# Cross-attention and 1-bit FFN on eight cores: the context is split by columns and all early loads go through one queue

### What is the reference?

```python
# per batch: x (512, 512), ctx (512, 256)
query = ctx @ Wq.T + bq                      # (512, 128)
key = ctx @ Wk.T + bk                        # (512, 128)
attention = softmax(query @ key.T, axis=-1)  # (512, 512)
x = x + layernorm(x) @ attention.T
# quant_act: 8 bits, per group of 64; quant_weight: sign(w) * mean(abs(w))
y = quant_act(layernorm(x))
h = silu(y @ quant_weight(w1).T) * (y @ quant_weight(w2).T)
x = x + quant_act(h) @ quant_weight(w3).T
```

### What was edited?

The context is stored and loaded as two halves of 256 columns, each with both feature chunks. K is computed as two halves in two banks, VectorE adds the bias to each by itself, and the order on TensorE becomes K first half, a filler, Q first half, K second half, the first half of energy tile 0, Q second half, the rest of the energies. Tiles 0 and 1 of the energies are computed in two column halves. The loads of the context and of Wq move to SyncE's queue, in the order Wk, first half, Wq, second half, x, transposed x. The fillers write to the bank of the last energy tile.

```diff
--- before.py
+++ after.py
@@ -62,7 +62,7 @@
     x_in = nc.dram_tensor("x_rows", [P, RT, N], F32, kind="ExternalInput").ap()
-    ctx_in = nc.dram_tensor("ctx_t", [CT, P, N], F32, kind="ExternalInput").ap()
+    ctx_in = nc.dram_tensor("ctx_t", [2, P, CT, HALF], F32, kind="ExternalInput").ap()
     xt_in = nc.dram_tensor("x_cols", [P, NT, ROWS], F32, kind="ExternalInput").ap()
@@ -105,7 +105,7 @@
         wqt = sb("wqt", [P, CT, D], at=early)
-        ctxt = sb("ctxt", [P, CT, N], at=early)
+        ctxt = sb("ctxt", [P, 2, CT, HALF], at=early)
         kt = sb("kt", [P, N], at=early)
@@ -144,7 +144,7 @@
         bank = [stack.enter_context(nc.psum_tensor(f"bank{i}", [P, CH], F32)) for i in range(8)]
-        K_BANK, Q_BANK = bank[0], [bank[1], bank[2]]
+        K_BANK, Q_BANK = [bank[0], bank[7]], [bank[1], bank[2]]
         ENERGY_BANK = [bank[3], bank[4], bank[5], bank[6]]
@@ -160,7 +160,7 @@
         wk_loaded, wq_loaded, x_loaded, xt_loaded = (sem(n) for n in ("wk_loaded", "wq_loaded", "x_loaded", "xt_loaded"))
-        ctx_loaded = [sem(f"ctx{c}_loaded") for c in range(CT)]
+        ctx_loaded = [sem(f"ctx{h}_loaded") for h in range(2)]
         raw_loaded = [sem(f"raw{s}_loaded") for s in range(RING)]
@@ -224,7 +224,9 @@
             sp.dma_start(wkb[:], wkb_in).then_inc(wk_loaded, 16)
-            sp.dma_start(ctxt[:, 1, :], ctx_in[1]).then_inc(ctx_loaded[1], 16)
+            sp.dma_start(ctxt[:, 0, :, :], ctx_in[0]).then_inc(ctx_loaded[0], 16)
+            sp.dma_start(wqt[:], wq_in).then_inc(wq_loaded, 16)
+            sp.dma_start(ctxt[:, 1, :, :], ctx_in[1]).then_inc(ctx_loaded[1], 16)
             sp.dma_start(xs[:], x_in).then_inc(x_loaded, 16)
@@ -423,33 +425,49 @@
 
-            pe.wait_ge(warm_ready, 1)
-            keep_warm(WARM, bank[7])
-
-
-            pe.wait_ge(wk_loaded, 16)
-            for c in range(CT):
-                pe.wait_ge(ctx_loaded[c], 16)
-                mm = nc.tensor.matmul(K_BANK[:], wkb[:, c * D:(c + 1) * D], ctxt[:, c, :], start=(c == 0),
-                                      stop=(c == CT - 1))
-                if c == CT - 1:
-                    mm.then_inc(k_done, 1)
-                keep_warm(1, bank[7])
-            pe.wait_ge(wq_loaded, 16)
-            for h in range(2):
+            def keys(h):
+
                 for c in range(CT):
-                    mm = nc.tensor.matmul(Q_BANK[h][:, 0:HALF], wqt[:, c, :], ctxt[:, c, h * HALF:(h + 1) * HALF],
+                    mm = nc.tensor.matmul(K_BANK[h][:, 0:HALF], wkb[:, c * D:(c + 1) * D], ctxt[:, h, c, :],
+                                          start=(c == 0), stop=(c == CT - 1))
+                mm.then_inc(k_done, 1)
+
+            def queries(h):
+
+                for c in range(CT):
+                    mm = nc.tensor.matmul(Q_BANK[h][:, 0:HALF], wqt[:, c, :], ctxt[:, h, c, :],
                                           start=(c == 0), stop=(c == CT - 1))
...
 
-
-            pe.wait_ge(k_ready, 1)
-            for i in range(NT):
+            def energies(i, first, last):
+
                 h, r = divmod(i * P, HALF)
-                if r == 0:
-                    pe.wait_ge(q_ready[h], 1)
-                nc.tensor.matmul(ENERGY_BANK[i][:], qt[:, h, r:r + P], kt[:], start=True,
-                                 stop=True).then_inc(energy_done, 1)
+                pe.wait_ge(q_ready[h], 1)
+                pe.wait_ge(k_ready, last)
+                cols = slice(first * HALF, last * HALF)
+                mm = nc.tensor.matmul(ENERGY_BANK[i][:, cols], qt[:, h, r:r + P], kt[:, cols], start=True, stop=True)
+                if last == 2:
+                    mm.then_inc(energy_done, 1)
+
+            pe.wait_ge(warm_ready, 1)
+            keep_warm(WARM, ENERGY_BANK[3])
+
+
+            pe.wait_ge(wk_loaded, 16)
+            pe.wait_ge(ctx_loaded[0], 16)
+            keys(0)
+            keep_warm(1, ENERGY_BANK[3])
+            pe.wait_ge(wq_loaded, 16)
+            queries(0)
+            pe.wait_ge(ctx_loaded[1], 16)
+            keys(1)
+            energies(0, 0, 1)
+            queries(1)
+            energies(0, 1, 2)
+            energies(1, 0, 1)
+            energies(1, 1, 2)
+            energies(2, 0, 2)
+            energies(3, 0, 2)
 
@@ -585,8 +603,6 @@
 
-            act.dma_start(ctxt[:, 0, :], ctx_in[0]).then_inc(ctx_loaded[0], 16)
-            act.dma_start(wqt[:], wq_in).then_inc(wq_loaded, 16)
             nc.scalar.activation(first_exp[:], warm[:, 0:1], ACT.Exp)._wait_ge(warm_ready, 1).then_inc(table_ready, 1)
@@ -825,7 +841,9 @@
             dve.wait_ge(wk_loaded, 16)
-            nc.vector.tensor_scalar(kt[:], K_BANK[:], wkb[:, CT * D + 1:CT * D + 2], None, ALU.add)._wait_ge(k_done, 1).then_inc(k_ready, 1)
+            for h in range(2):
+                nc.vector.tensor_scalar(kt[:, h * HALF:(h + 1) * HALF], K_BANK[h][:, 0:HALF], wkb[:, CT * D + 1:CT * D + 2], None,
+                                        ALU.add)._wait_ge(k_done, h + 1).then_inc(k_ready, 1)
             dve.wait_ge(x_loaded, 16)
@@ -990,7 +1008,7 @@
             "x_rows": np.ascontiguousarray(rows.reshape(RT, P, N).transpose(1, 0, 2)),
-            "ctx_t": np.ascontiguousarray(ctx[b].T.reshape(CT, P, N)),
+            "ctx_t": np.ascontiguousarray(ctx[b].T.reshape(CT, P, 2, HALF).transpose(2, 1, 0, 3)),
             "x_cols": np.ascontiguousarray(rows.T.reshape(NT, P, ROWS).transpose(1, 0, 2)),
```

### Where does the old version spend its time?

The page is one execution under the profiler, slowest core; times in us unless marked ns, Lnnn a source line. Parts: engine busy times, 40 slices in busy tenths (PEclk is TensorE's granted clock), DMA queues, the critical chain, the costliest instruction groups (busy, mean ns, idle before and its releaser), DMA issues.

```text
span 77.7 us, 1341 instructions; the slowest of 8 cores (77.1 to 77.7 us)
## 1 busy us (share of the span) xinstructions
PE 71.3 (92%) x358; PEld 51.6 (66%) x358; DVE 59.4 (76%) x135; ACT 54.5 (70%) x63; POOL 6.6 (8%) x19
## 2 busy tenths in 40 slices
PE   2994999889999799999999999999999999999960
PEld 2982763479858358765556755676768877888850
DVE  0000458975898999999999998899994979894970
ACT  0700046599999499999999999565999699682000
POOL 4000000991040040000000000000000000000000
DMA  0888999999999999499963858997000000000043
GB/s 0 214 197 291 329 289 304 337 337 325 329 363 363 333 333 329 118 282 274 236 245 59 287 211 244 312 202 299 4 0 8 0 4 0 0 0 0 0 149 121
DMA packets 3174, 15.02 MB, mean 193 GB/s; under 512 B 352, under 2 KB 1120, under 8 KB 1632
## 3 DMA queue, kind: packets, MB, share of 16 engines
q1 hardware_dynamic: 2592, 14.29, 58.6%
q10 hardware_dynamic: 576, 0.66, 2.7%
HBM read 14.42 MB, written 0.52 MB: 192 GB/s over the span
## 4 chain that ended last, share of the span: by engine, by line
PE 69%; ACT 11%; DMA 8%; issue 4%; DVE 4%; SPq 0%; ACTq 0%
PE bank L367 38%; PE bank L398 17%; DMA ctxt<-ctx_t 8%; ACT sign L543 5%; PE bank L382 5%; PE bank L416 2%; PE bank L451 2%; PE bank L441 2%; DVE nmax L656 2%; ACT L603 2%; ACT probs L558 2%; PE bank L433 1%; ACT sign L553 1%; PE bank L346 1%; DVE probs L663 1%
## 5 line engine op out<-in xcount | busy, mean ns | idle before, releaser
L543 ACT ACTIVATE sign<-raw 128x2048 fp32r<-128x2048 f32 x12 | 22.6, 1922 | 0.0
L367 PE MATMUL bank<-sign,in_lo 128*128 128x512 f32 x64 | 19.5, 433 | 0.0
L367 PE MATMUL bank<-sign,in_hi 128*128 128x512 bf16 x64 | 16.8, 388 | 0.6 <-ACT in_hi L566 0.6
L367 PEld LDWEIGHTS bank<-sign,in_lo 128*128 128x128 f32 x64 | 12.0, 188 | 3.7
L367 PEld LDWEIGHTS bank<-sign,in_hi 128*128 128x128 f16 x64 | 5.7, 99 | 7.2 <-issue 2.6
L553 ACT ACTIVATE raw<-raw 128x2048 f32<-128x2048 f32 x5 | 9.6, 1923 | 0.0
L651 DVE TENSOR_REDUCE abs_sums<-raw 128x1 f32<-128x2048 f32 x4 | 9.1, 2277 | 0.0
L585 ACT CAST hid_hi<-bank 128x512 fp32r<-128x512 f32 x8 | 4.7, 591 | 5.6 <-PE bank L382 5.6
L398 PE MATMUL bank<-sign,hid_hi 128*128 128x512 f32 x28 | 7.9, 403 | 0.0
L398 PE MATMUL bank<-sign,hid_lo 128*128 128x512 f32 x28 | 7.7, 402 | 0.0
L424 PE MATMUL bank<-warm 128*128 128x128 f32 x28 | 5.6, 364 | 1.5 <-DVE warm L825 1.5
(11 more groups left out here) (79 smaller groups left out, 100.1 us busy)
## 6 DMA issues: line engine op xcount, KB each, us to landing
raw<-w_t SPq DMA_DIRECT2D x12, 1024.0 KB, 12.5
xs<-x_rows SPq DMA_DIRECT2D x1, 512.0 KB, 7.1
xt<-x_cols SPq DMA_DIRECT2D x1, 512.0 KB, 8.3
ctxt<-ctx_t ACTq DMA_DIRECT2D x1, 256.0 KB, 3.6
ctxt<-ctx_t SPq DMA_DIRECT2D x1, 256.0 KB, 6.0
out<-outs SPq DMA_DIRECT2D x2, 128.0 KB, 1.8
out<-outs ACTq DMA_DIRECT2D x2, 128.0 KB, 1.9
wkb<-wk_b SPq DMA_DIRECT2D x1, 129.0 KB, 3.3
```

What stands on the lines that cost most here:

```text
L367: mm = nc.tensor.matmul(UP_BANK[u][y][:], (in_hi, in_lo)[part][:, t, k, :], upper_halves(signs) if part == HI else signs, start=(k == 0 an ...
L543: nc.scalar.activation(sign[j][:], raw[j % RING][:], ACT.Sign).then_inc(signed[j], 1)
```

### What were the times without the change?

| | |
|---|---|
| median of 3 runs | 80.09 us (79.88 to 80.23) |
| profiled execution | 79.28 us, span 77.7 us |
| span of the cores | 77.1 to 77.7 us |
| granted TensorE clock | 1.000 on every core |
| PE | 71.3 us busy, 92% |
| DVE | 59.4 us busy, 76% |
| ACT | 54.5 us busy, 70% |
| moved by DMA | 15.02 MB, mean 193 GB/s |

### What happened to the run time?

The kernel now needs 0.67% more time.

The changed kernel took 80.62 us (median of 20 runs), the kernel before 80.10 us in the same comparison (also 20). The ratio is 1.0067, with a 95% interval of 1.0047 to 1.0088: slower by 0.5 to 0.9%, where 1.2% less was forecast. The profiled execution took 80.30 us. On two other chips the same kernel gave 1.0031 (0.998 to 1.0082) and 1.0016 (0.9994 to 1.0038). The size of the loss differs from chip to chip, and on these two the interval includes no loss at all; nowhere was the forecast gain of 1.0 us seen. The medians in this document are over all executions, while the ratios leave out those that stand apart, being long or having four cores slower than the other four; in the last of these comparisons they are 6 of the 14 of the changed kernel, at 80.9 to 81.4 us instead of 79.4 to 79.8, and one of the 23 of the kernel before, at 88.9.

What follows compares the result with a forecast made beforehand. TensorE waiting for loads bounds the first 14 us, then waits through VectorE and ScalarE, and TensorE from 26 us. Energies ending at 13.0 instead of 14.1 give about -1.0 us, 80.09 to 79.1; range 78.6 to 80.0.

Steps and rivals of the forecast that it cites:

- That TensorE waits for the context, and that it can start with the first half alone: Start of K: TensorE, ready since 5.28 us, resumes at 7.62 before the change; first half estimated to land at 5.0 to 5.3.
- That the second half would land near 6.9 us, before it is wanted at 7.5: Second context load, for K's second half: 770 KB of loads at the earlier rates land near 6.9 us, wanted at about 7.5.
- The other side that the forecast named: Early loads: one queue slower, or second transfer near 7.5 us; energies end near 15.2, time about 81.2; chance of slower 0.10.
- That a 256-column half costs 0.24 us an instruction: TensorE, K to energies: 0.24 us per 256-column instruction; K 1.9, filler 0.2, Q 1.9, energies 3.6, together 7.6 us.
- That x lands at about 9 us, as before: Load of x for VectorE's statistics: lands at about 9 us, just early enough for them ahead of the first maximum.
- That the later weights meet slack: Weight loads on one queue: issued later by some 0.9 us, which meets slack and adds no time.

### Why was the prediction wrong?

The main cause of the measured 0.67% is the move of all early loads to one queue, not the halves. With the queue changed alone, K, Q and energies left as they were, the kernel took 1.0078 times the time before (1.0052 to 1.0105); with the halves alone, first half and Wq on ScalarE's queue, it took 1.0005 times (0.9976 to 1.0034). Both were measured on one chip, but another than that of the result, and the whole change was not measured there. In the first 8 us the mean core moved 148 GB/s after the change and 177 before. That is 0.23 MB less, or 0.7 us at the some 330 GB/s of the stretch behind. The other profiles with one queue moved up to 162 GB/s, which is 0.4 us.

- **That TensorE waits for the context, and that it can start with the first half alone: right.** The first half landed at 4.5 to 5.8 us, 5.1 in the mean, against 5.0 to 5.3 estimated, and K started at 5.2 to 5.9 us.
- **That the second half would land near 6.9 us, before it is wanted at 7.5: wrong, and this is the main step that failed.** It was reckoned from the GB/s of a kernel with two queues. It landed at 7.7 in the mean and at 8.6 on the worst core, later than the second chunk before (7.0, at worst 7.5). The second part of K started at 8.3 instead of 7.5; on four of the eight cores it waited for this landing, on the other four TensorE was still at the first halves of K and Q. The energies ended at 13.7 in the mean, where they had ended at 13.8 before and 1.1 us less was forecast.
- **The other side that the forecast named, one queue slower than two or a second transfer at about 7.5, at a cost of 1.1 us: the cause was there, the price too high.** The first halves of K and Q do run ahead of the wait.
- **That a 256-column half costs 0.24 us an instruction: wrong for the first half of K on half of the cores.** On the slowest core it took 1.91 us for four instructions, and the second half 1.03; the eight cores took 1.0 to 2.0. The rate was taken from products at 8.8 us and later. On two of the slow cores the second half of the context lay ready 1.0 and 1.6 us before TensorE came to it. In the kernel before, a slow first product of K ran in the time of the wait for the second chunk: the second part of K started at most 0.5 us behind its landing. On another chip the slowest core of the changed kernel took 2.05 us for the first half of K, was still at half rate at 10.2 us, ended its energies at 15.7 and stood 1.5 us above all others. So the halves would give less than was summed up even with an early second half; how much less was not measured.
- **That x lands at about 9 us, as before: wrong.** It landed at 10.1 in the mean. VectorE's order has the statistics of x, 1.3 us, ahead of the first maximum, and the maximum started 1.2 to 1.3 us behind the start of the statistics on every core. The first maximum came at 11.46 us against 11.22 before, where the forecast had its energy ready at 10.3. Even an early second half would have met this wait. With the queue changed alone x landed at 9.6 and was not yet the limit: there the late context held the first maximum, by 0.31 us in the mean. Moving the statistics behind the first two maxima was no cure: 1.0212 times the time before, since they then delay the normalisation.
- **That the later weights meet slack: wrong in the profile of the result.** The sum over the sixth chunk to be loaded waited 0.88 us for its load on the slowest core, and TensorE 0.43 us for the sum. All eight cores had a wait of a sum for its weights, the longest 0.8 to 1.6 us; two of eight had one before. Not all of it counts: from the first projection to the end the mean core lost 0.43 us, and with the queue changed alone no such wait reached the end. With the two late sums left out, the changed kernel took 0.9977 times the time before (0.9955 to 0.9998), and the same edit on the kernel before 0.9996 times (0.9972 to 1.0019), so the kernel before gains nothing from it. On one chip together the changed kernel gave 1.0016 with the waits and 0.9989 without, a difference within its uncertainty, so that the waits cost time is likely and not shown. Their part stays open.
- **A term that the forecast did not have: the spread over the cores.** It gave the late load one landing time for all, but the time is that of the slowest of eight. The spans lay within 0.6 us before and within 1.3 us after; the mean core's last output came 0.57 us later, the slowest core's span grew by 1.0.

What makes one queue slower was not told apart by a run. The transposed x is issued at 3.37 instead of 2.43 us, and the transfers may also go forward more slowly in one queue. The traces speak for the second. The difference arose from 3.0 to 4.5 us, where the mean core moved 188 GB/s after and 326 before, and in that stretch work was not lacking: by 3.0 us the four loads up to the second half, 769 KB, had been issued in the changed kernel, and under 0.2 MB had moved. The Trainium skill, "DMA: Bandwidth & Descriptors", section "Issuing engines are not separate DMA queues", says that starting transfers from several engines saves only the time to issue them, as all run on the same 16 engines. The measurement here does not bear this out: more was moved with two issuing engines even where enough had been issued, and in the first 8 us seven profiles with one queue moved 148 to 162 GB/s, three with two queues 173 to 178.

### What carries over to other kernels?

A transfer behind others must be priced with its own place in its own queue: the rates seen here with two issuing engines (173 to 178 GB/s in the first 8 us) did not hold for one (148 to 162), and what is gained on the first piece can be lost on the second piece, on the next tensor and on everything behind it. When loads are reordered, list every consumer of each load that moves, in the order of its engine, and look at the slowest core, not the mean. Ahead of a piecewise start of TensorE, check that its operations already run at full rate at that time: a slow start that was hidden behind a wait comes to light when the wait is taken away.

### What was not expected of the hardware?

TensorE is at half rate for a time that differs from core to core. Here is the view by line of K's products in the kernel after, first core 0, then core 3 (durations in ns, least, median and largest):

```profile
L431 PEld LDWEIGHTS bank<-ctxt,wkb x8: 186/190/190, 5.2 to 8.7; 128*128 128x128 f32 x8
L431 PE MATMUL bank<-ctxt,wkb x8: 379/379/455, 5.2 to 8.9; 128*128 128x256 f32 x8
```

```profile
L431 PEld LDWEIGHTS bank<-ctxt,wkb x8: 186/262/337, 5.2 to 8.8; 128*128 128x128 f32 x8
L431 PE MATMUL bank<-ctxt,wkb x8: 379/506/634, 5.4 to 9.0; 128*128 128x256 f32 x8
```

A weight load takes 333 to 337 ns at first and 190 ns later. In the profiles of before and after the first one of 190 ns started anywhere from 4.6 to 7.7 us, though fillers had run since 1.5 us on all cores. In two other profiles of kernels with the halves one core still had loads of 337 and 320 ns, at 10.2 and 10.7 us. Four products of 256 columns cost 1.9 us ahead of the step and 1.0 behind it, as at 1.2 and 2.4 GHz, while the column of the granted clock reads 1.00 throughout; what the rows show is the durations. The Trainium skill, "TensorE: Matmul & The Clock Gate", section "Part 1: The HAM clock gate", says that the array starts at 1.2 GHz and that the change to 2.4 GHz comes at a point that differs from run to run; the durations here agree.
